# First batch of a fused image and text kernel: constants, end products, output tiles and second norm in another order

### What does this kernel compute?

```python
gray = einsum('bchw,c->bhw', x, (0.2989, 0.587, 0.114))
edge = abs(conv3x3(gray, scharr)).sum(over the 2 directions) / 2     # 256 tokens of 256
h = concatenate([edge, txt], axis=1)                                 # 8 x 333 x 256

# mixer: h = h + attn(layernorm(h)), with attn(x) = x + out
n = layernorm(x) * ln_g + ln_b
mixed = conv of 3 taps along the tokens, each feature by itself, + mix_b
u, xs = tanh(mixed @ Wi + bi), tanh(mixed @ Wsin + bsin)
decay, select = sigmoid(mixed @ Wd + bd), sigmoid(mixed @ Wsel + bsel)
state[t] = decay[t] * state[t-1] + (1 - decay[t]) * xs[t]            # along the tokens
y = select * state @ Wso + bso
g = sigmoid(mixed @ Wg + bg)
out = (g * y + (1 - g) * u) @ Wout + bout

# feed-forward: h = h + ffn(layernorm(h)), weights are booleans read as +1 and -1
f = concatenate([x, -x])                                             # 512
f = relu(s0 * f @ K0) * 2                                            # 1024
f = relu(s1 * f @ K1) * 2                                            # 1024
f = s2 * f @ K2                                                      # 256
```

### What does the change do?

The taps' columns and the column constants are loaded by the SyncE queue, behind the blocks of the first image and behind the row constants, where ScalarE's queue had issued them. VectorE's small operations on these constants go later, between the steps of the first norm. TensorE makes the end tokens in two parts, the text's ahead of the transposes of tile 0. Output products, second norm and transposes take the tiles in the order text, first, second (2, 0, 1), where it was 0, 1, 2; convolution rows of batch 1 go between them. The residual product of tile 1 goes ahead of the state projection. Conversions of w0 go to other places. ScalarE converts slice 5 of w1 after the text's second normalisation and slice 6 after the second output of layer 1. gray_green of batch 2 stays ahead of first_step, and gray_blue of batch 2 moves into it, behind norm1_bias(1, 1).

```diff
@@ -377,10 +377,13 @@
                 for c in (0, 2):
                     sp.dma_start(img[:, 0, c, j], x[0, c, j * P:(j + 1) * P]).then_inc(ld_block[c][j], 16)
             sp.sem_inc(st_out.sem, st_out.start)
+            with nc.allow_non_contiguous_dma(reason="eighteen taps, by their column"):
+                sp.dma_start(taps3[:], row_pack[0:18].rearrange("(c y x) -> x c y", c=2, y=3)).then_inc(ld_taps3, 16)
             load_image(1, 1)
             sp.wait_ge(h0_clear, 1)
             load_text(0)
             sp.dma_start(rows_all[:], row_pack.partition_broadcast(P)).then_inc(ld_rows, 16)
+            sp.dma_start(cols[:], col_pack).then_inc(ld_col, 16)
             sp.wait_ge(seam_clear, 2)
             load_seam(0)
             sp.dma_start(k0_raw[:], k0.rearrange("(f p) n -> p f n", p=P)).then_inc(ld_k[0], 16)
@@ -444,8 +447,8 @@
                 nc.gpsimd.tensor_tensor(rs1[:, 1, t:t + 1], var1[:, 1, t:t + 1], neg_half[:, 0:1], ALU.pow).then_inc(first_rs, 1)
             pool.wait_ge(first_var, NT + 1)
             nc.gpsimd.tensor_tensor(rs1[:, 0], var1[:, 0], neg_half[:], ALU.pow).then_inc(first_rs, 1)
-            for t in range(NT):
-                pool.wait_ge(first_var2, t + 1)
+            for k, t in enumerate(FIRST_TILES):
+                pool.wait_ge(first_var2, k + 1)
                 nc.gpsimd.tensor_tensor(rs2[:, t:t + 1], var2[:, t:t + 1], neg_half[:, 0:1], ALU.pow).then_inc(first_rs2, 1)
             rsqrt1(1)
             with pool.Fori(0, B - 3, 2) as b0:
@@ -550,9 +553,10 @@
             def first_step():
 
                 h0_high(0, 0)
+                h0_high(0, 1)
                 w1_convert(6, 7)
-                for q in range(1, NPAIR):
-                    h0_high(0, q)
+                h0_high(0, 2)
+                h0_high(0, 3)
                 edge_first(2, 0, 0, edge_init.sem, edge[0])
                 w1_convert(7, NH)
                 normalize(1, 1)
@@ -626,14 +630,14 @@
             def keep_first_residual():
                 act.wait_ge(first_rows, 2)
                 act.wait_ge(h1_clear, 1)
-                for t in range(NT):
+                for k, t in enumerate(FIRST_TILES):
                     rows = P if t < 2 else TXT
-                    act.wait_ge(first_stats2, t + 1)
+                    act.wait_ge(first_stats2, k + 1)
                     act_fn(h1[0:rows, 0, t], FIRST_OUT[t][0:rows], ACT.Identity,
                            bias=nmr[0:rows, 0, 0, t:t + 1]).then_inc(h1_ok.sem, 1)
 
             def normalize2_text_first():
-                act.wait_ge(first_nmr2, NT)
+                act.wait_ge(first_nmr2, 1)
                 act_fn(norm2[:, 2], FIRST_OUT[2], ACT.Identity, scale=rs2[:, 2:3], bias=nmr2[:, 2:3]).then_inc(norm2_ok.sem, NT)
 
 
@@ -641,9 +645,6 @@
                 act.dma_start(img[:, 0, 1, j], x[0, 1, j * P:(j + 1) * P]).then_inc(ld_block[1][j], 16)
             act.wait_ge(table_set, 1)
             act_fn(table_out[:], table_in[:], ACT.Sigmoid)
-            with nc.allow_non_contiguous_dma(reason="eighteen taps, by their column"):
-                act.dma_start(taps3[:], row_pack[0:18].rearrange("(c y x) -> x c y", c=2, y=3)).then_inc(ld_taps3, 16)
-            act.dma_start(cols[:], col_pack).then_inc(ld_col, 16)
             act.wait_ge(taps_set, 1)
             act.wait_ge(ident_set, 2)
             band_middle(0, 0)
@@ -677,8 +678,8 @@
             gate_g(0, (1,))
             w1_convert(3, 5)
             keep_first_residual()
+            normalize2_text_first()
             w1_convert(5, 6)
-            normalize2_text_first()
             edge_fold_first(1, 1, (0,))
             act.wait_ge(sgn_set, 2)
             x2_high(0)
@@ -915,17 +916,18 @@
 
             def norm2_stats_first(t):
 
-                wait(dve, pe_out, 0, t + 1)
+                wait(dve, pe_out, 0, FIRST_TILES.index(t) + 1)
                 V.bn_stats(st2[:, t], FIRST_OUT[t]).then_inc(first_stats2, 1)
 
             def norm2_variance_first(t):
-                dve.wait_ge(first_stats2, t + 1)
+                k = FIRST_TILES.index(t)
+                dve.wait_ge(first_stats2, k + 1)
                 V.bn_aggr(mom2[:, t], st2[:, t]).then_inc(first_mom2, 1)
-                dve.wait_ge(first_mom2, t + 1)
+                dve.wait_ge(first_mom2, k + 1)
                 V.tensor_scalar(var2[:, t:t + 1], mom2[:, t, 1:2], EPS, None, ALU.add).then_inc(first_var2, 1)
 
             def norm2_bias_first(t):
-                dve.wait_ge(first_rs2, t + 1)
+                dve.wait_ge(first_rs2, FIRST_TILES.index(t) + 1)
                 V.scalar_tensor_tensor(nmr2[:, t:t + 1], mom2[:, t, 0:1], -1.0, rs2[:, t:t + 1],
                                        ALU.mult, ALU.mult).then_inc(first_nmr2, 1)
 
@@ -937,8 +939,9 @@
                 V.scalar_tensor_tensor(nmr2[:], mom2[:, :, 0], -1.0, rs2[:], ALU.mult, ALU.mult).then_inc(ln2.sem, 1)
 
             def normalize2_first(t):
-                dve.wait_ge(first_nmr2, t + 1)
-                wait(dve, h1_ok, 0, t + 1)
+                k = FIRST_TILES.index(t)
+                dve.wait_ge(first_nmr2, k + 1)
+                wait(dve, h1_ok, 0, k + 1)
                 V.tensor_scalar(norm2[:, t], FIRST_OUT[t], rs2[:, t:t + 1], nmr2[:, t:t + 1],
                                 ALU.mult, ALU.add).then_inc(first_norm2, 1)
 
@@ -1010,6 +1013,7 @@
                 norm1_variances(1)
                 h0_low(0, 3)
                 norm1_bias(1, 1)
+                gray_blue(2, 0)
                 edges(2, 0, 0, 1)
                 residual_bias(1, 1)
                 norm1_residual(1)
@@ -1110,33 +1114,31 @@
             band_outer(0, 2)
             for dx in range(3):
                 band_outer(1, dx)
-            dve.wait_ge(ld_col, 16)
-            V.tensor_tensor(mix_scale[:], col_g.unsqueeze(2).to_broadcast([P, NF, 3]), col_mixw, ALU.mult).then_inc(mid_const, 1)
-            V.tensor_tensor(mix_shift[:], col_b.unsqueeze(2).to_broadcast([P, NF, 3]), col_mixw, ALU.mult).then_inc(mid_const, 1)
-            dve.wait_ge(mid_const, 2)
-            V.tensor_scalar(end_shift[:], mix_shift[:, :, 0:3:2], -1.0, None, ALU.mult).then_inc(mid_const, 1)
-            V.tensor_tensor(mid_shift[:], mix_shift[:, :, 0], mix_shift[:, :, 1], ALU.add).then_inc(mid_const, 1)
+            gray_green(1, 1)
             dve.wait_ge(ld_rows, 16)
             V.tensor_scalar(sgn[:], s_in, 0.0, None, ALU.is_ge).then_inc(sgn_set, 1)
-            gray_green(1, 1)
+            gray_blue(1, 1)
             dve.wait_ge(sgn_set, 1)
             V.tensor_scalar(sgn[:], sgn[:], 2.0, -1.0, ALU.mult, ALU.add).then_inc(sgn_set, 1)
-            dve.wait_ge(mid_const, 4)
-            V.tensor_tensor(mid_bias[:], mid_shift[:], mix_shift[:, :, 2], ALU.add).then_inc(mid_const, 1)
-            gray_blue(1, 1)
-            dve.wait_ge(mid_const, 5)
-            V.tensor_tensor(mid_bias[:], mid_bias[:], col_mixb, ALU.add).then_inc(mid_const, 2)
             tile_stats_first(2)
             dve.wait_ge(sgn_set, 2)
             V.tensor_scalar(w1_aff[:, 0:1], sgn[:, 1:2], 2.0 * H2_SCALE, None, ALU.mult).then_inc(aff_set, 1)
             V.tensor_scalar(w1_aff[:, 1:2], sgn[:, 1:2], -H2_SCALE, None, ALU.mult).then_inc(aff_set, 1)
             tile_moments_first(2)
-            dve.wait_ge(mid_const, 7)
-            V.tensor_tensor(end_bias[:], end_shift[:], mid_bias[:].unsqueeze(2).to_broadcast([P, NF, 2]), ALU.add).then_inc(mid_const, 1)
+            dve.wait_ge(ld_col, 16)
+            V.tensor_tensor(mix_scale[:], col_g.unsqueeze(2).to_broadcast([P, NF, 3]), col_mixw, ALU.mult).then_inc(mid_const, 1)
+            V.tensor_tensor(mix_shift[:], col_b.unsqueeze(2).to_broadcast([P, NF, 3]), col_mixw, ALU.mult).then_inc(mid_const, 1)
             tokens_first(0, 0)
+            dve.wait_ge(mid_const, 2)
+            V.tensor_scalar(end_shift[:], mix_shift[:, :, 0:3:2], -1.0, None, ALU.mult).then_inc(mid_const, 1)
+            V.tensor_tensor(mid_shift[:], mix_shift[:, :, 0], mix_shift[:, :, 1], ALU.add).then_inc(mid_const, 1)
             tile_stats_first(0)
+            dve.wait_ge(mid_const, 4)
+            V.tensor_tensor(mid_bias[:], mid_shift[:], mix_shift[:, :, 2], ALU.add).then_inc(mid_const, 1)
             tile_moments_first(0)
             tile_bias_first(2)
+            dve.wait_ge(mid_const, 5)
+            V.tensor_tensor(mid_bias[:], mid_bias[:], col_mixb, ALU.add).then_inc(mid_const, 2)
             tokens_first(0, 1)
             tile_stats_first(1)
             tile_bias_first(0)
@@ -1145,39 +1147,41 @@
             V.tensor_scalar(var1[:, 0], mom1[:, :, 1], EPS, None, ALU.add).then_inc(first_var, 1)
             tile_bias_first(1)
             normalize_first(1)
+            dve.wait_ge(mid_const, 7)
+            V.tensor_tensor(end_bias[:], end_shift[:], mid_bias[:].unsqueeze(2).to_broadcast([P, NF, 2]), ALU.add).then_inc(mid_const, 1)
             end_taps_first()
             V.tensor_tensor(s_mag[:], s_in, sgn[:], ALU.mult).then_inc(mag_set, 1)
```

(87 more changed lines are left out.)

### Where does the old version spend its time?

One profiled execution on the slowest core, in us unless ns is written; L12 is line 12 of the kernel. 1 busy time (PEld: TensorE's weight loads), 2 busy tenths in 40 slices (PEclk: granted clock), 3 DMA queues, 4 the chain that ended last, 5 costly groups with the idle time before them and its releaser, 6 DMA issues.

```text
span 338.4 us, 6023 instructions
## 1 busy us (share of the span) xinstructions
PE 333.1 (98%) x2222; PEld 238.5 (70%) x2222; DVE 269.2 (80%) x596; ACT 155.1 (46%) x272; POOL 29.5 (9%) x49
## 2 busy tenths in 40 slices
PE   8999999999999999999999999999999999999996
PEld 7767675786677866787666866777666875777665
DVE  4888889989997999889998899979998875625222
ACT  4478766158504662158413664057522644034110
POOL 5201010030001100101001100101001100000000
PEclk9999999999999999999999999999999999999999
DMA  7860230002400123001500123001200010001001
GB/s 207 290 163 0 63 104 0 2 1 81 126 2 0 42 64 102 2 1 41 165 0 0 40 62 102 0 0 42 72 2 0 4 39 2 1 0 42 2 0 40
DMA packets 15660, 16.14 MB, mean 48 GB/s; under 512 B 2375, under 2 KB 13859, under 8 KB 15639
## 3 DMA queue, kind: packets, MB, share of 16 engines
q1 hardware_dynamic: 15092, 15.51, 14.6%
q10 hardware_dynamic: 547, 0.35, 0.4%
HBM read 9.96 MB, written 2.73 MB: 37 GB/s over the span
## 4 chain that ended last, share of the span: by engine, by line
PE 94%; DVE 2%; DMA 1%; ACT 1%; issue 0%; SPq 0%; DVEq 0%; ACTq 0%
PE psQ L1308 25%; PE psQ L1309 24%; PE psQ L1366 7%; PE psA L1233 5%; PE psB L1233 5%; PE psB L1301 5%; PE psA L1197 3%; PE psQ L1317 2%; PE psB L1240 2%; PE psQ L1377 2%; PE psQ L1222 2%; PE psA L1291 2%; PE psB L1244 1%; PE psB L1309 1%; PE psB L1308 1%; DMA img<-in_x_dram 1%
## 5 line engine op out<-in xcount | busy, mean ns | idle before, releaser
L1308 PE MATMUL psQ<-r0h,w 128*128 128x333 f16 x512 | 145.8, 304 | 0.0
L1309 PE MATMUL psQ<-r0l,w 128*128 128x333 f16 x512 | 145.7, 304 | 0.0
L538 ACT ACTIVATE r<-psQ 128x666 f16<-128x666 f32 x32 | 23.2, 724 | 104.5 <-PE psQ L1309 104.5
L1308 PEld LDWEIGHTS psQ<-r0h,w 128*128 128x128 f16 x512 | 49.5, 97 | 26.4 <-issue 3.4
L740 DVE SCALAR_TENSOR_TENSOR edge<-gray,taps,edge 128x512 f32<-128x512 f32 x96 | 67.1, 745 | 0.2
L1309 PEld LDWEIGHTS psQ<-r0l,w 128*128 128x128 f16 x512 | 49.5, 97 | 23.1
L958 DVE SCALAR_TENSOR_TENSOR r<-psQ,r 128x666 f16<-128x666 f32 x32 | 27.3, 852 | 31.6 <-ACT r L538 31.6
L1366 PE MATMUL psQ<-w,r 128*128 128x256 f16 x224 | 26.9, 272 | 0.0
L440 POOL TENSOR_TENSOR rs<-var,neg_half 128x3 f32<-128x3 f32 x7 | 8.6, 1235 | 184.2 <-DVE var L933 184.2
L1366 PEld LDWEIGHTS psQ<-w,r 128*128 128x128 f16 x224 | 21.6, 98 | 2.8
L958 DVE SCALAR_TENSOR_TENSOR r0l<-psQ,r0h 128x666 f16<-128x666 f32 x24 | 19.8, 847 | 2.9 <-ACT r0h L538 2.9
(11 more groups left out here) (172 smaller groups left out, 489.7 us busy)
## 6 DMA issues: line engine op xcount, KB each, us to landing
img<-in_x_dram SPq DMA_DIRECT2D x7, 768.0 KB, 5.0
gray<-gray SPq DMA_DIRECT2D x12, 225.8 KB
out_dram<-outb SPq DMA_DIRECT2D x7, 256.0 KB
k_raw<-in_L_ffn_k_dram SPq DMA_DIRECT2D x1, 1024.0 KB, 6.9
w_in<-in_w_pack_dram SPq DMA_DIRECT2D x1, 704.0 KB, 8.3
h<-in_txt_dram SPq DMA_DIRECT2D x8, 77.0 KB
out_dram<-outb SPq DMA_DIRECT2D x7, 77.0 KB
img<-in_x_dram SPq DMA_DIRECT2D x4, 128.0 KB, 3.4
```

The source lines that it names most:

```text
L538: act_fn(dst[:, 2 * q:2 * q + 2, 0:S], src[:, :, 0:S], ACT.Relu).then_inc(done.sem, 1)
L1308: mm(dst, lhs, high[:, k, 0:S], start=first, stop=False)
L1309: return mm(dst, lhs, low[:, k, 0:S], start=False, stop=last)
```

### How long did it take before?

| | before |
|---|---|
| median of 3 runs | 339.61 us |
| the profiled execution, its own time | 340.16 us |
| its span | 338.4 us |
| PE busy | 333.1 us (98%) |
| DVE busy | 269.2 us (80%) |
| ACT busy | 155.1 us (46%) |
| POOL busy | 29.5 us (9%) |
| granted clock of TensorE | 1.00 in all slices |

### Did it help?

The edit hardly moved the run time (+0.33%).

The changed kernel takes 340.88 us (median of 7 runs, 340.74 to 341.21) against 339.93 us (339.44 to 340.02, 7 runs) for the kernel before on the same chip. The ratio is 1.0033, with a 95% interval of 1.0021 to 1.0044: slower by about 1 us. In a later comparison of 20 runs the kernel before had 339.81 us. The profiled execution of the changed kernel took 340.74 us, its span is 338.9 us (before: 340.16 and 338.4).

A forecast was written before the change was run, and what follows sets the result against it. The prediction took TensorE, busy 98% of the span, as the bound. Gains of 1.5 and 0.15 us against 1.6 us lost came to near nothing, perhaps slightly better through work shed on VectorE: 339.3 us, between 338.1 and 340.6.

The forecast's parts named there:

- TensorE bounds the kernel: Whole kernel: TensorE busy 98% of the span, so only the first feed-forward block's start and new waits behind it count.
- Gains of 1.5 us ahead of the feed-forward block: First feed-forward block would start near 34.7 us, where it started at 36.19, and its second layer near 39.5.
- 0.15 more: A further 0.15 us of gain counted in the closing sum, with no place or row given.
- 0.2 for two small loads: Beside the first image's load: fewer small transfers there gain about 0.2 us.
- 0.8 for the end products in halves and the earlier residual product: Before the state projection: halved end products start conversions about 0.5 us earlier; second tile's residual product fills a wait, 0.3.
- 0.5 for the order of the second norm: Second norm: text tile first, a weight conversion off its path, convolution rows between transposes; gain about 0.5 us.
- A new wait of 1.6 us for slice 7: Second layer: late gray_blue delays the last weight slice to about 46.2 us, wanted at 44.6; stall of 1.6 us.
- the sum on the old clock: Slice 7's ready time in the earlier kernel's times: 43.65 + 0.68 + 0.65 + 1.23, about 46.2 us.
- The normalisation behind the conversion: After the last weight slice's conversion on ScalarE: it pushes the next transposes by as much as the 1.6 us stall.
- Sum near nothing: Whole kernel: 1.5 and 0.15 us gained, 1.6 lost; forecast 339.3 us, chances 0.40 faster, 0.35 same, 0.25 slower.
- VectorE's lighter work: Work shed on VectorE may tip the sum slightly to the good side; no size given.
- The other side: Strongest way to slower: early gains shrink to 0.8 us by VectorE's constants in its token chain, stall stays whole; 340.5 us.

### Why was the prediction wrong?

**The main cause.** The change costs 1.0 us because the last step of the third image's gray sum (gray_blue, 0.69 us on VectorE) was moved behind the bias of the first step, where it starts 4.9 us later (42.30, was 37.36), and ScalarE's in-order queue carries that lateness to the weights and to the normalisation that TensorE wants next. With this one operation put back the changed kernel takes 338.60 us, not 340.88; with it alone moved in the kernel before, 342.04 us, not 339.81. Two measurements with opposite surroundings give 2.3 and 2.2 us for it (2.0 without one execution of the second in which TensorE's clock fell). Everything else in the change gives 1.2 us.

**Where the time went.** The table follows TensorE from its start to the transposes of the next batch in layer 3, in us, one trace of each kernel.

| stretch | before | changed | changed, gray_blue put back |
|---|---|---|---|
| to the start of the first tile's normalisation on VectorE | 15.56 | 14.77 | 15.01 |
| to the first convolution product behind the output products | 16.13 | 15.50 | 15.07 |
| to the first product of the feed-forward block | 4.50 | 4.54 | 4.54 |
| to the first product of layer 2 that reads slice 7 | 8.61 | 10.12 | 8.64 |
| to the next batch's first transposes | 0.85 | 0.86 | 0.85 |
| these transposes, to the next row | 0.58 | 0.80 | 0.58 |
| to the text's products of layer 3 | 24.90 | 24.90 | 24.90 |
| these products, to the next row | 1.09 | 1.28 | 1.09 |
| to the next transposes | 1.31 | 1.31 | 1.31 |
| sum | 73.53 | 74.08 | 71.99 |

**Step by step.**

- *TensorE bounds the kernel, so that only the first batch can move the time.* Right. Behind the first step both kernels run at the same pace: from the transposes late in the first step to the first transposes of the step behind the next TensorE takes 37.75 us before (73.53 to 111.28) and 37.76 after (74.08 to 111.84).
- *Gains of 1.5 us ahead of the feed-forward block and 0.15 more: 0.2 for two small loads, 0.8 for the end products in halves and the earlier residual product, 0.5 for the order of the second norm.* The places were near (the block was forecast for 34.7 and its second layer for 39.5; 34.81 and 39.48 were measured), but part of that is luck, and the gain is 1.2 us by the medians (339.81 to 338.60). With the two loads put back on ScalarE's queue the kernel took 340.73 us, against 340.88: they gave nothing. The trace of the kernel before was itself long, in part by a late landing of the first image: its span of 338.4 us lies 0.35 above the median of 20 later ones (338.05). The end products and the residual product lie in the second row of the table, which gives 1.06 us with gray_blue put back, more than the 0.8. The order of the second norm lies in the third row, 4.50 us before and 4.54 after: it gave nothing, as TensorE had been idle there for only 0.24 us and still is for 0.25. For the 0.15 us the prediction gives no row; the small gap ahead of layer 2 did close, but came back at its fifth pair of products, which comes 6.06 us behind the block's start before, 6.10 after and 6.09 with gray_blue put back. The new place of slice 6 has thus no price that can be seen either.
- *A new wait of 1.6 us for slice 7 of the second layer's weights.* The mechanism was right, link by link: the bias at 42.22, gray_blue at 42.30, the edge initialisation at 43.02, the slice from 43.65 to 44.87, TensorE again at 44.93. From one product to the next TensorE needed 1.62 us there (43.31 to 44.93) in place of 0.14, so that the wait cost 1.48 us. Two readings behind the 1.6 were loose. The product that wants slice 7 stands at 44.80 in the trace before and not at 44.6, so that the sum on the old clock gives 1.4 us. And the bias did not wait for GpSimd until 43.57: its wait was 0.22 us, and the rest of the lateness is VectorE's other work ahead of it.
- *The normalisation behind the conversion pushes the next transposes by as much, 1.6 us in all.* This is the step that failed: one wait was taken as the whole price of the late operation. The transposes, already late by the slice, waited once more for the normalisation, 0.80 us to the next row in place of 0.58. And the text's products of layer 3, of which the prediction says nothing, took 1.28 us in place of 1.09, as VectorE was late with the last remainder (the low half of the operand) of layer 2: it started 0.09 us behind these products' start (71.58 and 71.49), with gray_blue put back 0.35 us ahead of it (69.24 and 69.59). The three make 1.48 + 0.22 + 0.19 = 1.9 us in the traces; the medians give 2.3 us (2.1 against the run with the two loads put back, 340.73 us, which has the same late operation). Of the difference 0.2 us stands in the first two rows of the table, where the changed kernel and the one with gray_blue put back run the same instructions, so it belongs to the executions and not to the change; the rest is how far the profiled execution lay from its median.
- *Sum near nothing, 339.3 us.* The sum failed on both sides: 1.2 us of gain stood for 1.65, and 2.2 to 2.3 us of loss for 1.6. The miss of 1.58 us is 0.44 from the gains, 0.68 from the loss, 0.20 from the starting point (339.61 us of three runs, where 20 gave 339.81) and 0.26 that were granted to VectorE's lighter work without a row (the terms themselves sum to 339.56).
- *The other side, 340.5 us, if the early gains shrink to 0.8 while the stall stays whole.* The time came out on this side, but otherwise: the gains shrank less, to 1.2 us, and the loss grew. The reason given for it, VectorE's small constants inside the token chain, was not it: from the first tile's tokens to the second tile's normalisation VectorE took 13.03 to 16.60 us before and 12.17 to 15.80 after, 3.57 and 3.63 us.

**Reordering its readers won back a part of the loss.** With the weight slice taken ahead of the edge initialisation the kernel took 339.51 us, 1.4 us less than the changed one: the slice came in time, the normalisation behind the edge initialisation did not, and the transposes took 1.32 us in place of 0.74. With the normalisation ahead too it took 339.89 us: the transposes were whole, but VectorE waited 1.67 us for the edge initialisation, and the products of the next batch's mixer waited for VectorE. Of the orders that were run, only the one with the operation put back gives 338.60 us. An operation whose own result was mostly read later (in the kernel before, four of its edge steps ran only from 49.91 us on) thus held back three things that could not wait.

The Trainium skill, PSUM — Partial Sum Buffer, section "Engine vs sequencer instructions", says that the queues of ScalarE, VectorE and GpSimd are strictly first in, first out. The changed kernel's trace agrees: ScalarE sat idle for 2.53 us ahead of the edge initialisation, with the bytes of the next weight slice long in memory. The Trainium skill, DMA: Bandwidth & Descriptors, section "Issuing engines are not separate DMA queues", says that DMAs issued by different engines run on the same 16 DMA engines and that issuing from several only saves issue time. The two runs agree: with the two small loads on ScalarE's queue 340.73 us, on SyncE's 340.88 us.

**What stays open.** Which of the remaining edits carries the 1.2 us of gain was not separated. The traces show where most of it arises (1.06 us between the first tile's normalisation and the end of the output products, where the end products are in halves and the second tile's residual product fills an idle place), but no run had one of them alone. The split of the late operation's loss into three parts is read from one trace of each kernel. And no run had the operation between its two places, for instance ahead of the last remainder of layer 1, so how late it could go without a price isn't known.

### What carries over to other kernels?

Before an operation is moved later on one engine, list the engines that wait for it and what stands behind each of these waits in program order; the price is set by the most urgent thing in those queues, not by the use of the result. When such a stall is found, count each consumer on its own (here a weight slice, a normalisation and VectorE's remainders), since TensorE pays them one after the other and not once. And set the lead that a reordering gives against the idle time that the limiting engine has in that stretch: where the trace shows hardly any, as ahead of this feed-forward block, a shorter chain beside it gave nothing.

### What did the runs show of the hardware that was not expected?

TensorE's clock can fall in a single execution of a kernel whose other executions keep it. In the profiled run of the kernel before with gray_blue alone moved, the windows of 1 us show (columns: stretch, its length, then busy time and instructions of PE, PEld, DVE, ACT and POOL, granted clock, DMA share and GB/s):

```profile
15.00:16.00 1.00, 0.49 (x4) 0.34 (x5) 0.75 (x5) 0.86 (x1) 0.54 (x1) 1.00 1.00 363
16.00:17.00 1.00, 1.00 (x11) 1.00 (x11) 0.65 (x3) 0.38 (x1) 0.93 (x2) 0.94 0.91 268
17.00:18.00 1.00, 1.00 (x4) 0.71 (x4) 0.91 (x4) 0.00 (x0) 0.00 (x0) 0.50 1.18 279
18.00:19.00 1.00, 1.00 (x5) 0.91 (x4) 0.00 (x0) 0.67 (x2) 0.00 (x0) 0.50 0.88 208
19.00:20.00 1.00, 1.00 (x4) 0.73 (x4) 0.89 (x2) 0.48 (x1) 0.00 (x0) 0.50 0.86 272
20.00:21.00 1.00, 1.00 (x6) 0.87 (x5) 0.96 (x3) 0.25 (x1) 0.00 (x0) 0.86 0.68 240
```

The granted clock was 0.50 of full speed, 1.2 GHz of 2.4, in three whole windows and in parts of those beside them, after TensorE had waited 0.39 and 0.51 us for two normalised tiles. From the first tile's normalisation to the state projection this execution took 5.68 us (15.30 to 20.98), where the profiled execution of the kernel before took 4.48 at full clock. That execution took 342.95 us, the other three of this kernel 341.80 to 342.27. One of 33 later executions of the kernel before had the same mean clock of 0.995 and took 340.82 us; of the 42 executions of the changed kernel and of its four variants none was below 0.999. The changed order fills that stretch with convolution rows, but so few falls don't show that this is why.
